# One pipeline per batch for the fronts of three attentions, operands loaded inside it, and a damped copy of q and k formed by GpSimd

## The edit

`norm_and_project` takes the place of the layer normalisation and of `project_qkv` in a and b, and `norm_and_centre` that of the layer normalisation and of `centre_and_split` in c. Each is one block, and its unit is one batch of 1024 tokens: while batch s is split, batch s+1 is normalised and turned. A store now carries 1024 tokens. The first `Operands.load` is issued by the same queue after the stores of batch 1 (a, b) or of batch 2 (c). The remainder of the split is formed in place. In b the damped q and k come from GpSimd, which also forms the third parts, as before in a and b; in c the third parts move from VectorE to GpSimd, the centring from VectorE to ScalarE, and the copy of the squared norms is left out. In a and b the heads' outputs get a tensor of their own.

```diff
...
-def project_qkv(nc, tag, XT, w_qkv, b_qk, b_v, V, parts_dram, scale, head_of, ident, safe, wide,
-                operands, damp=None):
...
+def norm_and_project(nc, tag, X, w, V, parts_dram, scale, head_of, ident, safe, wide, operands, fetch,
+                     damp=None, prepare=None):
...
     VERS = 1 if damp is None else 2
-    SPLITS = UNITS * VERS
-    RING = 4
-    BURSTS = UNITS // 4
+    UNITS = 2 * VERS
+    RING = 2 * UNITS
+    HALF_TILES = TPB // 2
...
+            def turn(s):
+                pe.wait_ge(normed, s + 1)
+                if s >= 1:
+                    pe.wait_ge(xt_out, s)
+                for t in range(TPB):
+                    last = pe.transpose(turned_ps[:, t, :], XN[:, s % 2, t, :], ident)
+                last.then_inc(turned, 1)
+
+            def project(s, which):
+                pe.wait_ge(xt_out, s + 1)
+                if s >= 1:
+                    pe.wait_ge(biased, (s - 1) * 2 + which + 1)
+                for c in range(SEQ // BANK):
+                    last = pe.matmul(qk_ps[:, which, c * BANK:(c + 1) * BANK], w["qkv"][:, which * D:(which + 1) * D],
+                                     XT[:, s % 2, c * BANK:(c + 1) * BANK], start=True, stop=True)
+                last.then_inc(projected, 1)
...
+            turn(0)
+            pe.wait_ge(weights_in, 1)
+            project(0, 0)
+            project(0, 1)
+            for s in range(BATCH):
+                more = s + 1 < BATCH
+                if more:
+                    turn(s + 1)
+                values(s, 0)
+                if more:
+                    project(s + 1, 0)
+                norms(s)
+                values(s, 1)
+                if more:
+                    project(s + 1, 1)
             pe.wait_ge(bound_step, 1)
...
+            def take(s, which):
+                x = s * UNITS + which
+                if s >= 2:
+                    dve.wait_ge(part3, x - RING + 1)
+                dve.wait_ge(projected, 2 * s + which + 1)
+                dve.tensor_scalar(full[:, x % RING, :], qk_ps[:, which, :], w["b_qk"][:, which:which + 1],
+                                  scale if which == 0 else 1.0, ALU.add, ALU.mult).then_inc(biased, 1)
+
+            def rest_of(s, i):
+                x = s * UNITS + i
                 dve.wait_ge(part1, x + 1)
-                dve.wait_ge(biased, x + 1)
-                if x >= RING:
-                    dve.wait_ge(part3, x - RING + 1)
-                dve.tensor_tensor(rest[:, b, :], full[:, b, :], parts[:, b, 0, :],
+                if i < 2:
+                    dve.wait_ge(squared, 2 * s + i + 1)
+                    if damp is not None:
+                        dve.wait_ge(damped, 2 * s + i + 1)
+                    dve.wait_ge(biased, 2 * s + i + 1)
+                dve.tensor_tensor(full[:, x % RING, :], full[:, x % RING, :], parts[:, x % RING, 0, :],
                                   ALU.subtract).then_inc(rest1, 1)
...
+            mean(0)
+            mean(1)
+            normalise_step(0)
+            dve.wait_ge(weights_in, 1)
+            for s in range(BATCH):
+                take(s, 0)
+                take(s, 1)
+                if s + 1 < BATCH:
+                    normalise_step(s + 1)
+                for i in range(UNITS):
+                    rest_of(s, i)
+                bias_values(s, 0)
+                if s >= 1:
+                    longest(s - 1)
+                if s + 2 < BATCH:
+                    mean(s + 2)
+                bias_values(s, 1)
...
-            for x in range(SPLITS + 1):
-                b = x % RING
-                if x < SPLITS:
-                    u, v = divmod(x, VERS)
-                    act.wait_ge(biased, x + 1)
-                    if x >= RING:
-                        act.wait_ge(stored[b], 16 * 3 * (x // RING))
-                    act.copy(parts[:, b, 0, :], full[:, b, :]).then_inc(part1, 1)
-                    if v == 0:
-                        if u >= 2 * RING:
-                            act.wait_ge(norm2_done, u // 4 - 1)
-                        act.activation(squares[:, u % (2 * RING), :], full[:, b, :], ACT.Square).then_inc(squared, 1)
-                if x >= 1:
-                    act.wait_ge(rest1, x)
-                    act.copy(parts[:, (x - 1) % RING, 1, :], rest[:, (x - 1) % RING, :]).then_inc(part2, 1)
...
+            def keep_turned(s):
+                act.wait_ge(turned, s + 1)
+                if s >= 2:
+                    act.wait_ge(v_done, 2 * (s - 1))
+                act.copy(XT[:, s % 2, :], turned_ps[:, :, :].rearrange("p t q -> p (t q)")).then_inc(xt_out, 1)
+
+            def first_part(s, i):
+                x = s * UNITS + i
+                if i < 2:
+                    act.wait_ge(biased, 2 * s + i + 1)
+                else:
+                    act.wait_ge(damped, 2 * s + i - 1)
+                if s >= 2:
+                    act.wait_ge(stored[x % RING], 16 * 3 * (x // RING))
+                act.copy(parts[:, x % RING, 0, :], full[:, x % RING, :]).then_inc(part1, 1)
+
+            def square_of(s, which):
+                x = s * UNITS + which
+                if s >= 1:
+                    act.wait_ge(norm2_done, s)
+                act.activation(squares[:, which, :], full[:, x % RING, :], ACT.Square).then_inc(squared, 1)
+
+            def second_part(s, i):
+                x = s * UNITS + i
+                act.wait_ge(rest1, x + 1)
+                act.copy(parts[:, x % RING, 1, :], full[:, x % RING, :]).then_inc(part2, 1)
+
+            spread(0)
+            spread(1)
+            keep_turned(0)
+            if prepare:
+                act.wait_ge(weights_in, 1)
+                prepare(act).then_inc(prepared, 1)
+            for s in range(BATCH):
+                first_part(s, 0)
+                first_part(s, 1)
+                square_of(s, 0)
+                square_of(s, 1)
+                for i in range(2, UNITS):
+                    first_part(s, i)
+                if s + 1 < BATCH:
+                    keep_turned(s + 1)
+                for i in range(UNITS):
+                    second_part(s, i)
+                if s + 2 < BATCH:
+                    spread(s + 2)
...
-            for x in range(SPLITS):
-                b = x % RING
+            def damp_of(s, which):
+                x = s * UNITS + 2 + which
+                pool.wait_ge(biased, 2 * s + which + 1)
+                pool.tensor_tensor(full[:, x % RING, :], full[:, (x - 2) % RING, :], damp, ALU.mult).then_inc(damped, 1)
+
+            def third_part(s, i):
+                x = s * UNITS + i
                 pool.wait_ge(part2, x + 1)
-                pool.tensor_tensor(parts[:, b, 2, :], rest[:, b, :], parts[:, b, 1, :],
+                pool.tensor_tensor(parts[:, x % RING, 2, :], full[:, x % RING, :], parts[:, x % RING, 1, :],
                                    ALU.subtract).then_inc(part3, 1)
+
+            if damp is not None:
+                pool.wait_ge(prepared, 1)
+            for s in range(BATCH):
+                if damp is not None:
+                    if s >= 2:
+                        pool.wait_ge(part3, (s - 1) * UNITS)
+                    damp_of(s, 0)
+                    damp_of(s, 1)
+                for i in range(UNITS):
+                    third_part(s, i)
...
-            for x in range(SPLITS):
-                u, v = divmod(x, VERS)
-                c, w = divmod(u, 2)
-                sp.wait_ge(part3, x + 1)
-                for part in range(3):
-                    slot = 2 - part if w else part
-                    sp.dma_start(parts_dram[v, w, :, slot * HD:(slot + 1) * HD, c * CHUNK:(c + 1) * CHUNK],
-                                 parts[:, x % RING, part, :]).then_inc(stored[x % RING], 16)
+            fetch(sp)
+            sp.sem_inc(weights_in, 1)
+            for s in range(BATCH):
+                for part, done in enumerate((part1, part2, part3)):
+                    for i in range(UNITS):
+                        x = s * UNITS + i
+                        v, which = divmod(i, 2)
+                        slot = 2 - part if which else part
+                        sp.wait_ge(done, x + 1)
+                        sp.dma_start(parts_dram[v, which, :, slot * HD:(slot + 1) * HD, s * SEQ:(s + 1) * SEQ],
+                                     parts[:, x % RING, part, :]).then_inc(stored[x % RING], 16)
+                if s == 1:
+                    for b in range(UNITS):
+                        sp.wait_ge(stored[b], 16 * 3)
+                    operands.load(sp, 0, 0)
             for b in range(RING):
-                sp.wait_ge(stored[b], 16 * 3 * (SPLITS // RING))
-            operands.load(sp, 0, 0)
+                sp.wait_ge(stored[b], 16 * 3 * 2)
...
-            project_qkv(nc, f"{tag}_qkv", XT, w["qkv"], w["b_qk"], w["b_v"], V, operands.parts_dram,
-                        1.0 / math.sqrt(HD), head_of, ident, safe, wide, operands, damp)
-        attend_all(wide, V, XN)
```

(256 more changed lines are left out.)

153 lines of the change are left out of this document (56 added, 97 removed).

## The computation

```python
# a: 16 heads of 8, scores with a linear distance bias
scores = jnp.einsum('bqhd,bkhd->bhqk', q, k) / math.sqrt(head_dim)
scores = scores + slopes[None, :, None, None] * bias[None, None]
...
# b: 16 heads of 8, scores times a decay of the distance
decay = jnp.exp(-jnp.abs(distance_decay[0]) * dist)
scores = scores * decay
...
# c: no weights, channels of a head centred over the tokens
x_centered = xh - jnp.mean(xh, axis=1, keepdims=True)
corr = jnp.einsum('bthd,bThd->bhtT', x_centered, x_centered)
corr = jax.nn.softmax(corr, axis=-1)
out = jnp.einsum('bhtT,bThd->bthd', corr, xh)
```

## Baseline

| | |
|---|---|
| time, median of 3 runs | 3529.94 us (3522.43 to 3530.14) |
| profiled execution, own time | 3535.8 us |
| its span | 3534.1 us |
| mean granted clock of TensorE | 0.931 of full speed |
| busy: PE, VectorE, ScalarE, GpSimd | 83%, 63%, 67%, 12% |
| front of a: first VectorE instruction, first score matmul | 15.8, 104.0 us |
| front of b: first operand store, first operand load, start of the loop's own loads | 1167.9, 1238.6, 1257.0 us |
| front of c: first VectorE instruction, first operand store, start of the loop's own loads | 2899.9, 2936.8, 2967.7 us |

### One profiled run, no edit

One profiled execution on the slowest core, in us unless ns is written; L12 is line 12 of the kernel. 1 busy time (PEld: TensorE's weight loads), 2 busy tenths in 40 slices (PEclk: granted clock), 3 DMA queues, 4 the chain that ended last, 5 costly groups with the idle time before them and its releaser, 6 DMA issues. The chain is left out here.

```text
span 3534.1 us, 54453 instructions
## 1 busy us (share of the span) xinstructions
PE 2941.5 (83%) x18300; PEld 1334.8 (38%) x18300; DVE 2218.7 (63%) x3824; ACT 2357.2 (67%) x3465; POOL 407.5 (12%) x265
## 2 busy tenths in 40 slices
PE   4788888899998468888889999888868654999997
PEld 2221223566665211111256666622236541111116
DVE  6677777677777757777767777767789863000004
ACT  5689887555454679999755544465524446999993
POOL 2000000000000400000000000055634310000002
PEclk9799999899999689999989999989979966999997
DMA  4444441000000544443100000000000004222210
GB/s 110 57 55 56 58 58 20 25 0 0 0 0 5 140 58 54 55 54 53 20 25 0 1 0 0 26 1 1 0 0 1 0 3 100 42 42 42 42 28 27
DMA packets 78736, 111.11 MB, mean 31 GB/s; under 512 B 11808, under 2 KB 42528, under 8 KB 77680
## 3 DMA queue, kind: packets, MB, share of 16 engines
q1 hardware_dynamic: 78544, 108.59, 18.4%
HBM read 80.85 MB, written 27.69 MB: 31 GB/s over the span
## 5 line engine op out<-in xcount | busy, mean ns | idle before, releaser
L1444 ACT ACTIVATE m_mix_hidden<-m_mix_up_ps 128x512 f32<-128x512 f32 x512 | 305.8, 597 | 295.4 <-PE m_mix_up_ps L1388 295.4
L823 ACT ACTIVATE b_direct_probs<-b_direct_s_ps 128x1024 f32<-128x1024 f32 x512 | 473.4, 1092 | 17.7 <-PE b_direct_o_ps L771 10.0
L823 ACT ACTIVATE c_att_probs<-c_att_s_ps 128x1024 f32<-128x1024 f32 x512 | 470.2, 1217 | 10.2 <-PE c_att_s_ps L751 7.3
L1396 PE MATMUL m_mix_down_ps<-m_w,m_mix_hidden 128*128 128x128 f32 x4096 | 474.8, 276 | 0.0
L1396 PEld LDWEIGHTS m_mix_down_ps<-m_w,m_mix_hidden 128*128 128x128 f32 x4096 | 467.2, 192 | 15.3 <-issue 15.3
L1388 PE MATMUL m_mix_up_ps<-m_mix_ZT,m_w 128*128 128x512 f32 x1024 | 471.9, 619 | 0.0
L823 ACT ACTIVATE a_direct_probs<-a_direct_s_ps 128x1024 f32<-128x1024 f32 (+10 forms) x512 | 431.9, 937 | 58.6 <-DVE a_direct_s_ps L852 40.1
L852 DVE SCALAR_TENSOR_TENSOR a_direct_s_ps<-distance,slopes,a_direct_s_ps 128x512 f32<-128x512 f32 (+3 forms) x512 | 355.5, 732 | 142.4 <-PE a_direct_s_ps L751 139.7
L849 DVE TENSOR_TENSOR b_direct_s_ps<-b_direct_s_ps,distance 128x512 f32<-128x512 f32 x512 | 335.7, 695 | 160.4 <-PE b_direct_s_ps L751 158.1
L838 DVE COPY c_out_t<-c_att_o_ps 128x512 f32 x32 | 22.1, 692 | 477.3 <-PE c_att_o_ps L771 477.2
L771 PE MATMUL a_direct_o_ps<-a_direct_probs,v_cols 128*32 128x512 f32 (+12 forms) x2168 | 271.4, 552 | 16.5 <-DVE a_out_t L838 15.2
(11 more groups left out here) (330 smaller groups left out, 3516.2 us busy)
## 6 DMA issues: line engine op xcount, KB each, us to landing
qk_parts<-b_qkv_parts SPq DMA_DIRECT2D x96, 128.0 KB, 2.4
qk_parts<-a_qkv_parts SPq DMA_DIRECT2D x48, 128.0 KB, 2.4
a_k_rows<-qk_parts SPq DMA_DIRECT2D x32, 192.0 KB
a_q_rows<-qk_parts SPq DMA_DIRECT2D x32, 192.0 KB
b_k_rows<-qk_parts SPq DMA_DIRECT2D x32, 192.0 KB
b_q_rows<-qk_parts SPq DMA_DIRECT2D x32, 192.0 KB
qk_parts<-c_split_parts SPq DMA_DIRECT2D x24, 256.0 KB, 3.8
c_k_rows<-qk_parts SPq DMA_DIRECT2D x32, 192.0 KB
```

What stands on the lines that cost most here:

```text
L823: act.activation(probs[:, J % 2, j, lo:hi], s_ps[:, slot(hg, n), lo:hi], ACT.Exp).then_inc(exped, 1)
L1396: last = pe.matmul(down_ps[:, t % 2, e, :], hidden[:, e * HALVES + h, t * P:(t + 1) * P], w["w2"][:, e * HALVES + h, :], start=(h == 0), s ...
L1444: act.activation(hidden[:, f, :], up_ps[:, f % UP_BANKS, :], ACT.Silu).then_inc(silu_done, 1)
```

## Timing with the edit

The edit saved 1.2% of the run time.

The changed kernel takes 3486.86 us (median of 4 runs, 3483.88 to 3495.62) against 3530.04 us for the kernel before: 43.2 us less, a ratio of 0.988 with a 95% interval from 0.9863 to 0.9896. The profiled execution took 3486.44 us, its span is 3484.7 us, and the mean granted clock of TensorE was 0.936 against 0.931.

What follows compares the result with a forecast made beforehand. The prediction took the fronts to be bound by chains, not by an engine. Gains of 7 + 3 us in a, 8 in b and 13 in c, rounded down to about 29 us, gave 3501 us, range 3484 to 3519.

Steps and rivals of the forecast that it cites:

- fronts bound by chains and not by an engine: In the fronts of a, b and c, where the change acts: chains set the time, no engine is the bound.
- The load leaves the end of each front: Fronts of a, b and c: the load's issue no longer follows the last store, 7 us in a, about as much in b.
- the 14 us between the last load issue and the first matmul of a: End of a's front: 14 us put down to choosing the loop's form, expected to stay, so no gain counted.
- An overlap of stores and normalising: Front of a: stores overlap normalising, given only 3 us because ScalarE, which normalises and splits at once, bounds the first batches.
- a store of twice the size costs little more: Stores: 24 of twice the size take 18.72 us against 36.31 us for 48, so each costs little more.
- 8 us in all in b: Front of b: whole gain 8 us, with VectorE losing 20.2 us of damping that GpSimd gains.
- GpSimd's products: Front of b: eight damping products of 1024 at about 2.4 us, making 57 us with 38.0 us of third parts.
- the cycle of a batch: Front of b: each batch takes a cycle, with waits, of about 18 us.
- 13 us in c: Front of c: gain of 13 us from the load leaving the end and stores overlapping the normalisation.
- The strongest way to the other side: Front of b: GpSimd's fp32 products take twice as long beside VectorE, adding some 25 us, for 3535 us; no chance given.

## Review

### Why the prediction held in direction and was short in size

The prediction said 3501 us with a range of 3484 to 3519; the kernel takes 3486.9, inside the range, with a gain of 43 us where 29 were forecast. Faster, and fronts bound by chains and not by an engine, was right. Below, a front's tail is the time from the end of its last store's issue to the first score matmul, and its split what lies ahead of that, from its first VectorE reduction on.

**The main cause.** The operand load no longer stands between the last store and the first score matmul, and the buffers are deep enough to hide it: 39.4 of the 42.5 us that the three fronts lost are tails. With the load put back to the end of the changed kernel the time was 3525.3 us, and the gain of 43 us was gone. It is a joint effect. The early load alone, in the kernel before, gave 3529.8 us, and the pipeline with its deeper buffers alone is that run with the late load, 3525.3 us against 3528.5 us for the kernel before in the same comparison, no gain that can be measured. The missing piece is the depth of the buffers: stores issued behind the load wait for it (one wait of 17.2 us in a), and with four buffers of 512 tokens the split soon stops for them. With eight buffers and the early load, the old code of a and b gave 3512.2 us, though its attention c was left as it was. Deeper buffers in the old code with the load left last were not run. Larger stores were not needed for most of it: with every store of a and b cut to the old size the changed kernel took 3497.5 us, and its three fronts together grew by 2.6 us.

**The load leaves the end of each front, 7 us in a and about as much in b.** The mechanism was right, the size of it was not. The tails of a, b and c lost 14.7, 13.3 and 11.4 us. The step that failed is that the 14 us between the last load issue and the first matmul of a "belong to the choice of the loop's form", and that they were let stand. They do belong to the choice, but most of them were the load's doing: where no load is in flight the loop starts 4.6 us (a) and 5.3 us (b) behind the value that decides, and a spare load that no matmul needs, put at the end of the changed kernel's fronts of a and b, made the loop start 13.6 and 12.7 us behind its last issue and the kernel take 3509.0 us.

The traces show where this time sits. With the load in flight or without it, an engine reads the deciding value in 0.29 to 0.55 us. These are the reads of the queue's engine in a, in the kernel before (load in flight) and in the changed one (ns, shortest/median/longest):

```profile
L1065 SPq TENSOR_LOAD <-a_wide x1: 483/483/483, 89.3 to 89.3; - x1
```

```profile
L1184 SPq TENSOR_LOAD <-a_wide x1: 483/483/483, 89.3 to 89.3; - x1
```

The branch behind the read is what differs. On TensorE it lasted 12.0 us in a and 10.7 in b before, and 3.4 and 3.7 after: 8.6 and 7.0 us of the tails' gain. So the 25.03 us of idle time that the trace of before puts down to the load ahead of a's first matmul were not a wait for operands in the main: TensorE's branch ended at 101.9 us, the matmul began at 104.0.

**An overlap of stores and normalising worth 3 us in a.** a lost 10.2 us where 10 were forecast, 7 for the load and 3 for this, but by two errors that cancel: its split grew by 4.5 us and did not shrink, and its tail lost twice what was said. That a's total came out was luck. What sets the split of a is not settled: the same code took between 65.1 and 69.5 us in three traces. TensorE's granted clock is a candidate: from 36 to 56 us it was at its upper level throughout before (1.00 of full speed), and in the changed kernel it changed between its two levels, for a mean of 0.67 in the trace with 69.5 us and 0.91 in the one with 65.1. But with the stores cut in two the mean was 0.91 as well, and the split took 69.3 us. That a store of twice the size costs little more, on which this term was built, held for its issue (0.60 us each in a before, 0.54 after, medians) but not for its landing (2.4 us from issue to landing before, 3.8 after).

**8 us in all in b.** This term was mis-sized too: b's front lost 23.7 us, 13.3 in the tail and 10.4 in the split. The parts of the estimate were good: GpSimd's products took 2.35 us each (2.4 forecast), and the cycle of a batch 16 to 20 us (18 forecast). Four cycles of 18 us and the 16 us that passed before the first of them are 88 us, and the split took 92.0; held against the 102.4 us of before, the estimate's own cycle would have given 10 us or more for the split alone. It is not the damping's leaving VectorE that shortens b's split, since with VectorE damping again it was shorter still, 86.6 us. The larger stores can have a part in it, since with stores of the old size it took 96.8. The rest was not taken apart.

**13 us in c.** It was 8.6 us. The stores did move ahead and the tail lost 11.4 us, but the split took 60.8 us against 58.0. A likely reason, not tested, is that ScalarE now alternates between splitting one batch and normalising a later one; c's third parts, now on GpSimd, also hold up VectorE there, by 2 us in one place.

**The strongest way to the other side, GpSimd's products at twice their price beside VectorE.** They ran at the forecast price and did not slow down. VectorE did: its normalising in b took 19.5 us in place of 8.6. So moving the damping to GpSimd was, as far as the runs show, a loss inside the gain: with VectorE damping again the kernel took 3478.0 us, 8.9 us less than the changed one, with intervals that overlap a little, and b's split was 5 us shorter.

The Trainium skill's page "Runtime: NRT & Kernel Launch", section "Instruction fetch mechanics", says that a taken branch whose target lies outside the window of loaded instructions forces a fetch by DMA before the engine goes on. The traces agree as far as they go: in a the engines took the branch at 89.8 to 90.2 us in both kernels; after, five packets of the instruction queues land between 90 and 92 us, while before, with the load issued from 82.7 to 88.7 us and still moving, one lands between 86 and 90 us and the next four not before 98. The reading of the value is not what the load holds up, as it took as long with the load as without. Whether it is the fetch that the load delays, or something else in the branch, no run here separates.

### What to carry to other kernels

Look at what a load at the end of a stage holds up besides its reader, and move it only together with buffers that let everything behind it in the queue be late: the early load alone gave nothing here, the pipeline with the deeper buffers alone gave nothing, and the two together gave 43 us. Before a term is called fixed because it belongs to a branch or a barrier, find a place in a trace where that branch or barrier is passed with nothing in flight, and read the branch's own duration. And work that moves to GpSimd costs VectorE time where both run at once, so the sum must hold VectorE's other operations at their stretched durations.

### What the runs showed of the hardware that was not expected

A branch on TensorE takes longer while a large load is in flight. The branch on the value that chooses the loop's form lasted 10.2 to 12.7 us in a and b of the three traces in which a load was issued just ahead of it, and 3.3 to 3.7 us in a and b of the five others.

VectorE can stand still beside GpSimd even in a tiny operation. In c after, two timelines, VectorE and GpSimd: an operation on 128 x 8 values, 0.17 us when alone, starts with a GpSimd subtraction and ends with it, 2.14 us later.

```profile
2876.06 2.14 DVE L1348 TENSOR_SCALAR c_split_neg_mean<-c_split_neg_mean 128x8 f32<-128x8 f32 x1
2878.12 1.21 DVE L1360 TENSOR_REDUCE c_split_total<-c_split_turned_ps 128x1 f32<-128x1024 f32 x1
```

```profile
2876.06 2.12 POOL L1456 TENSOR_TENSOR c_split_parts<-c_split_full,c_split_parts 128x1024 bf16<-128x1024 f32 x1 [16.15 <-ACT c_split_parts L1421]
```

Not every VectorE operation is touched: in the same front a reduction of 1024 columns took 1.20 to 1.22 us beside GpSimd and alone. The Trainium skill's "GPSIMD Engine Reference", section "Key points", says that GpSimd shares its SBUF interfaces with VectorE and contends with VectorE instructions that run in a two-port mode or read two SBUF operands. The trace agrees for the damping, which reads two (with VectorE damping, 1.21 us at its shortest and 3.14 us at its longest for the same shape, the longest begun at 1155.24 us inside a GpSimd subtraction that ended at 1157.30). The operation on 128 x 8 values shows how far it can go: it lasted as long as the whole GpSimd instruction beside it.
